# A two-layer gated cross-attention kernel: POOL's weight splitting among the attention's groups, constant matmuls in two waits for keys, and two norms moved on DVE

## The chip, the core and the metric

The kernel runs on one core of a Trainium2 chip. A core has five engines that run their own instruction streams and meet at semaphores: PE (TensorE, matmuls into PSUM banks), DVE (VectorE), ACT (ScalarE), POOL (GpSimd) and SP (SyncE, which here issues DMAs). TensorE's clock is granted at one of two levels, 1.2 or 2.4 GHz; the profile shows the granted clock as a share of the upper one. The metric is the device time of one execution in microseconds (us), lower is better.

## The reference

Two layers, each a cross-attention and a mixture-of-experts FFN with tanh-gated residuals, on x of 2 batches x 512 tokens x 128, and a context of 2 x 154 tokens x 128. Cut to what matters:

```python
x = x + tanh(g_xattn[0]) * attention0(layernorm(x), ctx)   # 16 heads of 64; q and k normalised per head
x = x + tanh(g_ffn[0]) * ffn0(layernorm(x))                # silu(x Wg), top 2 of 8 experts, capacity 160
x = x + tanh(g_xattn[1]) * attention1(ctx, ctx, layernorm(x))
x = x + tanh(g_ffn[1]) * ffn1(layernorm(x))                # top 1 of 8 experts, hidden 512, gelu

# attention0: q, k, v = x Wq, ctx Wk, ctx Wv; q, k = layernorm per head
#             out = softmax(q k^T / 8) v; out Wo + bo
# attention1: 16 heads of 8; f(z) = [exp(z), exp(-z)] of z = head W + b for q, k, v
#             out = softmax(f(q) f(k)^T / sqrt(128)) f(v); out Wfc^T + bfc
```

Here layernorm is over the last axis with eps 1e-5 and without scale or shift.

## The kernel before

Every engine's program is written out by hand, in order, with explicit semaphores; no scheduler moves anything. A wait holds everything behind it on its engine. Work that several places of the source share is in functions that take the engine as an argument.

**Projections.** Tokens lie in 8 tiles of 128. `JOBS` is the hand-written order of 12 jobs (4 of keys and values, 8 of queries), which PE (L1588 on), ACT, DVE and POOL all walk through. PE projects into pairs of banks (`project`, L1556). ACT squares (L1433) and DVE sums and normalises (L1071 for keys, L1079 for queries, with `s_km` and `s_qn` as signals). For keys, POOL writes a second copy (L1274 through `cast`, signal `s_km2`), and PE transposes them by groups of four heads in `keys_transposed(g)` (L1570), into banks 6 and 7. There are eight such groups, four for each batch; groups 0 and `NG` = 4 are the first of a batch. ACT then writes the transposed keys (L1466, L1470), queries as f16 (L1459), and POOL subtracts for the low halves (L1315, L1324). `busy(pe, bank, n)` (L351) issues n matmuls of constants into a bank, whose result nobody reads.

**First attention.** It runs in 8 groups of four heads (`attention_pe`, `attention_act`, `attention_dve`, `attention_pool`). For each group, PE makes scores for maxima (L382), DVE reads the maxima (L563), SP moves them as an extra row into the queries, and PE makes the shifted scores in five slots (L396, L401). ACT writes each slot's exps twice, as f32 `e32` and f16 `eh` (L538, L541), and POOL writes the difference `el` (L551), one piece per slot. PE sums and multiplies with the values (`summed`, `times_values`) once all five pieces of a group are there. `attention_pool` calls `beside(g)` behind each group; only g = 3 does something there, the bias of the output (L1331, L1333). PE projects the heads at the end (L453), DVE adds the residual (`residual`, L964), makes statistics and the norm (`ln_variance`, L980; `ln_scale`, L953 to L987). ACT makes the root between the two (`inverse`, L1412 and L1413) and copies the transposed norm.

**Splitting weights.** Behind the attention, POOL scales the FFN's gate and down weights and writes them as f16 high and low halves (L1350 to L1355), and zeroes the key blocks `kb` of the second attention (L1358), which lie where the first attention's keys `kT` lay. The signal `s_wg` tells PE that the halves are there, and SP that it may load the last FFN's expert weights over the staged ones.

**Second attention.** Eight groups again (`features_pe`, `features_dve`, `features_act`). PE makes scores for maxima (L635), DVE reads them (`features_max`, L764) and transposes them (L770), SP moves them into rows (L728), PE makes shifted scores (L647, L656), ACT exps, PE multiplies with values (L668, L673), DVE normalises (`weighted`, L775 to L780). The maxima of groups 0 and 1 come before the loop, ahead of the statistics and the norm of the second batch's tokens, `ln_variance(2, 1)` and `ln_scale(2, 1)`. Inside the loop `midway()` adds the first batch's residual when `it == GT - 3`, and `at_end()` makes that batch's last norm when `it == GT - 2`.

## Time and profile before

| | |
|---|---|
| median of 3 runs | 371.25 us |
| runs | 373.86, 369.6, 371.25 us |
| the profiled execution | 374.12 us, of which the span is 372.3 |
| busy: PE, DVE, ACT, POOL | 312.2, 253.3, 183.3, 163.3 us |
| mean granted TensorE clock | 0.904 |

The span is the time from the first to the last instruction of the one execution that the profiler recorded; the rest of its time lies around it. Busy times of engines overlap, so they don't add up to the span. In the views of the trace, "idle before it" names the instruction that released an engine from its wait.

### The profile page before, as it was taken

What the parts mean: (1) busy time and instruction counts of PE and PEld (TensorE: products, weight loads), DVE (VectorE), ACT (ScalarE), POOL (GpSimd) and SP (SyncE); (2) the same over time, 40 slices, a digit from 0 to 9 for tenths busy, and PEclk for the clock granted to TensorE, in tenths of its full rate; (3) what the DMA queues carried; (4) which work ended last, traced back from release to release, by engine and by line L of the source; (5) the groups of instructions that cost most, each with busy time, mean ns of one, the idle gap of its engine ahead of it and who ended that gap; (6) DMA issues with size and microseconds to landing.
All of it is one profiled execution on the core that took longest, in us unless ns stands there. A gap on an engine that the chain in (4) does not pass through costs nothing.

```text
span 372.3 us, 5935 instructions
## 1 busy us (share of the span) xinstructions
PE 312.2 (84%) x1987; PEld 159.5 (43%) x1987; DVE 253.3 (68%) x676; ACT 183.3 (49%) x368; POOL 163.3 (44%) x188
## 2 busy tenths in 40 slices
PE   0987997967899999999669999799999898057993
PEld 0433442434344444646544453333335264026881
DVE  5896779497477777438978997546666764405773
ACT  2353864761966666350169621245552712008991
POOL 4632754591855675569800100222233310620665
PEclk9996998755899999999998999699999996569996
DMA  7910000140000000000300000011212100154010
GB/s 235 300 47 0 0 3 0 15 169 2 1 2 2 0 3 0 2 2 3 114 0 2 1 0 3 1 57 57 62 58 70 46 0 2 71 150 107 24 34 5
DMA packets 13742, 15.35 MB, mean 41 GB/s; under 512 B 2944, under 2 KB 10123, under 8 KB 13584
## 3 DMA queue, kind: packets, MB, share of 16 engines
q1 hardware_dynamic: 12848, 13.38, 12.3%
q0 software_dynamic: 864, 1.58, 1.3%
q8 instruction: 17, 0.28, 0.3%
q14 instruction: 13, 0.11, 0.1%
HBM read 13.28 MB, written 4.01 MB: 46 GB/s over the span
## 4 chain that ended last, share of the span: by engine, by line
PE 48%; DVE 21%; issue 10%; POOL 9%; ACT 9%; DMA 2%; POOLq 0%; ACTq 0%; DVEq 0%
PE ps L635 7%; POOL el L551 6%; PE ps L1676 6%; PE ps L1556 4%; DVE e L987 2%; PE ps L622 2%; PE ps L1570 2%; PE ps L1724 2%; PE ps L1738 2%; PE ps L673 2%; PE ps L678 2%; PE ps L453 2%; PE ps L668 2%; PE ps L647 2%; PE ps L351 2%
## 5 line engine op out<-in xcount | busy, mean ns | idle before, releaser
L551 POOL TENSOR_TENSOR el<-e,eh 128x512 f16<-128x512 f32 x40 | 45.5, 1157 | 33.6 <-ACT eh L541 33.6
L764 DVE TENSOR_REDUCE qT<-ps 128x2 f32<-128x308 f32 x64 | 27.4, 470 | 21.6 <-PE ps L635 21.6
L538 ACT ACTIVATE e<-ps 128x512 f32<-128x512 f32 x40 | 24.6, 616 | 29.4 <-PE ps L401 14.9
L1379 POOL TENSOR_TENSOR big<-stage,big 128x512 f16<-128x512 f32 x16 | 18.6, 1182 | 44.1 <-ACT big L1517 44.1
L563 DVE TENSOR_REDUCE mx<-ps 128x2 f16<-128x308 f32 x64 | 27.8, 480 | 8.8 <-PE ps L382 8.3
L635 PE MATMUL ps<-kT,big 64*128 64x308 f32 x128 | 29.1, 486 | 2.3 <-DVE qT L764 2.2
L1395 POOL DMA_INDIRECT out<-work,ids_i x15 | 16.7, 1117 | 24.9 <-DVE work L1265 17.7
L1556 PE MATMUL ps<-stage,ctxT 128*128 128x512 f32 x48 | 24.9, 666 | 1.0 <-DVE work L1079 0.8
L1676 PE MATMUL ps<-big,work 128*128 128x512 f16 x96 | 22.8, 395 | 2.7 <-DVE work L1126 2.7
L541 ACT ACTIVATE eh<-ps 128x512 f16<-128x512 f32 x40 | 24.8, 620 | 0.0
L351 PE MATMUL ps<-ident 128*128 128x512 f16 x36 | 12.9, 487 | 13.7 <-issue 13.6
L1315 POOL TENSOR_TENSOR big<-work,big 128x252 f16<-128x252 f32 x32 | 20.3, 668 | 7.7 <-ACT big L1459 7.7
L396 PE MATMUL ps<-qT,kT 128*128 128x512 f16 x64 | 20.1, 404 | 4.0 <-ACT eh L541 4.0
L635 PEld LDWEIGHTS ps<-kT,big 64*128 64x128 f32 x128 | 12.9, 190 | 24.4 <-DVE qT L764 16.8
L1570 PE MATMUL ps<-ident,work 128*128 128x128 f32 x64 | 16.8, 322 | 6.3 <-POOL work L1274 5.0
L382 PE MATMUL ps<-kT,qT 128*128 128x154 f16 x128 | 17.0, 256 | 5.9 <-ACT qT L517 2.3
L1556 PE MATMUL ps<-stage,el 128*128 128x512 f32 x32 | 19.3, 733 | 0.2 <-DVE vc L1097 0.2
L1433 ACT ACTIVATE work<-ps 128x512 f32<-128x512 f32 x24 | 13.6, 592 | 10.8 <-PE ps L1556 10.8
L734 ACT ACTIVATE big<-ps,fbias,cols 128x512 f32<-128x512 f32 x8 | 6.2, 778 | 24.7 <-PE ps L622 24.7
L1538 ACT ACTIVATE stage<-ps,b1s 128x128 f32<-128x128 f32 x60 | 17.1, 367 | 1.7 <-PE ps L1724 1.6
L1570 PEld LDWEIGHTS ps<-ident,work 128*128 128x128 f32 x64 | 9.9, 155 | 18.7 <-issue 14.3
L816 ACT ACTIVATE e<-ps 128x512 f32<-128x512 f32 x6 | 3.6, 597 | 28.9 <-PE ps L808 28.9
(267 smaller groups left out, 717.9 us busy)
## 6 DMA issues: line engine op xcount, KB each, us to landing
stage<-w_in SPq DMA_DIRECT2D x16, 256.0 KB, 2.9
sorted_tokens<-unused_in SPq DMA_DIRECT2D x1, 1927.5 KB, 13.4
stage<-wdown_in SPq DMA_DIRECT2D x1, 1024.0 KB, 4.7
work<-sorted_tokens SPq DMA_DIRECT2D x3, 258.0 KB, 5.3
work<-sorted_tokens SPq DMA_DIRECT2D x3, 256.0 KB, 3.4
stage<-wk_in SPq DMA_DIRECT2D x1, 512.0 KB, 3.5
pay<-x_in SPq DMA_DIRECT2D x1, 512.0 KB, 7.9
stage<-wv_in SPq DMA_DIRECT2D x1, 512.0 KB, 8.7
```

Of the source, the lines that this page charges most:

```text
L351: pe.matmul(ps[:, bank, :], ident16[:], ident16[:].unsqueeze(1).to_broadcast([P, N // P, P]), start=True, stop=True)
L396: last = pe.matmul(ps[:, s_bank(n), :], kT[:, w, b, h, 0:KA], qT[:, g % 3, slot, :], start=(w == 0), stop=(w == 1))
L538: act.activation(e32[:, slot, :], ps[:, s_bank(i), :], ACT.Exp).then_inc(s_e, 1)
L541: act.activation(eh[:, it % 2, slot, :], ps[:, s_bank(i), :], ACT.Exp).then_inc(s_eh, 1)
L551: pool.tensor_tensor(el[:, g % 2, slot, :], e32[:, slot, :], eh[:, g % 2, slot, :], ALU.subtract).then_inc(s_el, 1)
L563: dve.tensor_reduce(mx0[:, g % 2, 2 * half:2 * half + 2, j], ps[:, half, 0:2 * M].rearrange("p (u m) -> p u m", u=2), AX.X, ALU.max).then_ ...
L635: pe.matmul(ps[:, max_bank(TB * g + t, u), 0:2 * M], qT1[lo:hi, g, t * P:t * P + P], kb[lo:hi, g, 2 * u:2 * u + 2, 0:M], start=True, stop= ...
L764: dve.tensor_reduce(mx1[:, g % 2, t, 2 * u:2 * u + 2], ps[:, max_bank(TB * g + t, u), 0:2 * M].rearrange("p (j m) -> p j m", j=2), AX.X, A ...
L1315: last = pool.tensor_tensor(qs[:, t, h:h + G, 1, 0:HD - 1], qn[:, t % 2, h:h + G, 0:HD - 1], qs[:, t, h:h + G, 0, 0:HD - 1], ALU.subtract)
L1556: pe.matmul(pair(n)[:, half, :], x, w[:, half * 512:half * 512 + 512], start=True, stop=True)\
L1570: last = pe.transpose(ps[:, 6 + j // 2, o:o + w], km[0:w, c, h0 + j].rearrange("p a d -> p (a d)"), ident[0:w, 0:w])
L1676: last = pe.matmul(ps[:, 2 * (t % 2) + u, :], hh0[:, c, a, t * P:(t + 1) * P], wds[:, w, c, u * 512:u * 512 + 512], start=(n == 0), stop=( ...
```

## The change

It has four parts. POOL's splitting of the weights and the zeroing of the key blocks move from behind the first attention into `beside(g)`: gate weights behind group 0, scaling of the down weights behind 1, their f16 copy behind 2, their low halves behind 4 and 5, and the zeroing of the first batch's key blocks behind 6; the second batch's follow the last group. The key blocks are now zeroed through the keys' own layout, one batch at a time. PE gets 4 matmuls of constants in front of key group 0 and 13 in front of group 4, and loses one behind each of four score tiles of group 1. On DVE the maxima of group 1 move behind the variance of the second batch. And the last norm of the first batch's tokens moves from `at_end` into `midway`, one group earlier.

```diff
@@ features_pe
             for t in range(TB):
                 scores_for_max(1, t)
-                busy(pe, 2, 1)
@@ features_dve
                 if it == GT - 3:
                     midway()
-                if it == GT - 2:
-                    at_end()
@@ vector
                 if t == T - 1:
                     features_max(dve, 0)
-                    features_max(dve, 1)
...
             last.then_inc(s_mv, 1)
             ln_variance(2, 1)
+            features_max(dve, 1)
             ln_scale(2, 1)
             def midway():
                 residual(1, 0)
                 ln_variance(3, 0)
+                ln_scale(3, 0)
-            features_dve(dve, link, midway, lambda: ln_scale(3, 0))
+            features_dve(dve, link, midway)
@@ gpsimd, beside0(g)
+                if g == 0:
+                    pool.wait_ge(dma["wgate"], 16)
+                    scaled(wgf)
+                    link(cast(wgs[:, 0, :], wgf))
+                    pool.tensor_tensor(wgs[:, 1, :], wgf, wgs[:, 0, :], ALU.subtract).then_inc(s_wg, 1)
+                if g == 1:
+                    pool.wait_ge(dma["wdown"], 16)
+                    scaled(wdf)
+                if g == 2:
+                    pool.wait_ge(s_qt, 2 * NG)
+                    link(cast(wd_hi, wdf))
+                if g in (4, 5):
+                    for a in (0, 512):
+                        a += 1024 * (g - 4)
+                        last = pool.tensor_tensor(wd_lo[:, a:a + 512], wdf[:, a:a + 512], wd_hi[:, a:a + 512], ALU.subtract)
+                    if g == 5:
+                        last.then_inc(s_wg, 1)
+                if g == 6:
+                    zeroed(0)
...
+            def scaled(w):
                 link(pool.tensor_scalar(w, w, WS, 0.0, ALU.mult, ALU.add))
...
+            def zeroed(b):
+                pool.wait_ge(s_s2, SL * NG * (b + 1))
+                pool.wait_ge(s_mx, 2 * G * NG * (b + 1))
+                for w in range(2):
+                    last = pool.memset(kT[:, w, b].rearrange("p h k -> p (h k)").bitcast(F32), 0.0)
+                link(last)
+            attention_pool(pool, beside0)
+            zeroed(1)
...
-            for i in range(0, GT, 2):
-                last = pool.memset(kb[:, i:i + 2].rearrange("p i j k -> p (i j k)"), 0.0)
-            link(last)
@@ tensor, keys_transposed(g)
+                if g == 0:
+                    pe.wait_ge(s_cst, 1)
+                    pe.wait_ge(s_km, 4)
+                    busy(pe, 7, 4)
+                if g == NG:
+                    busy(pe, 7, 8)
+                    pe.wait_ge(s_km, 7)
+                    busy(pe, 7, 5)
                 pe.wait_ge(s_km2, 2 * b + 2)
```

In the three places below a row gives the line, the instruction, the tile that it writes and those that it reads, and how often it stands there in a row. Lines after the change are up to 25 higher or 3 lower than before.

On POOL, from the last low halves of the projections to the zeroing of the key blocks, before:

```order
L1315 TENSOR_TENSOR big<-work,big 128x4x63 x4
L551 TENSOR_TENSOR el<-e,eh 128x512 x20
L1331 TENSOR_SCALAR obo<-rows,th 128x128
L1333 TENSOR_TENSOR pay<-pay,obo 128x8x128
L551 TENSOR_TENSOR el<-e,eh 128x512 x20
L1350 TENSOR_SCALAR wgs<-stage 128x256
L1351 TENSOR_SCALAR stage<-stage 128x256
L1354 TENSOR_TENSOR wgs<-stage,wgs 128x256
L1350 TENSOR_SCALAR big<-stage 128x2048
L1351 TENSOR_SCALAR stage<-stage 128x2048
L1354 TENSOR_TENSOR big<-stage,big 128x512 x4
L1358 MEMSET kT 128x1280 x4
```

The same place now, from the second group's el pieces on (five per group):

```order
L1363 TENSOR_SCALAR stage<-stage 128x2048
L551 TENSOR_TENSOR el<-e,eh 128x512 x5
L1272 TENSOR_SCALAR big<-stage 128x2048
L551 TENSOR_TENSOR el<-e,eh 128x512 x5
L1329 TENSOR_SCALAR obo<-rows,th 128x128
L1331 TENSOR_TENSOR pay<-pay,obo 128x8x128
L551 TENSOR_TENSOR el<-e,eh 128x512 x5
L1347 TENSOR_TENSOR big<-stage,big 128x512 x2
L551 TENSOR_TENSOR el<-e,eh 128x512 x5
L1347 TENSOR_TENSOR big<-stage,big 128x512 x2
L551 TENSOR_TENSOR el<-e,eh 128x512 x5
L1370 MEMSET kT 128x1280 x2
```

The splitting (`stage` to `big`) and half of the zeroing (`kT`) now stand between the groups' el pieces instead of behind the fortieth.

On DVE, before the second attention's loop, from the first maxima to the norm of the second batch's tokens, before:

```order
L764 TENSOR_REDUCE qT<-ps 128x2 x8
L770 STREAM_TRANSPOSE qT<-qT 128x128
L764 TENSOR_REDUCE qT<-ps 128x2 x8
L770 STREAM_TRANSPOSE qT<-qT 128x128
L1176 BN_STATS st<-pay 128x6
L1179 BN_AGGR mv<-st 128x2
L1188 TENSOR_TENSOR pay<-pay,work 128x128
L1189 BN_STATS st<-pay 128x6
L1192 BN_AGGR mv<-st 128x2 x2
L980 TENSOR_SCALAR lnv<-mv 128x4
L953 TENSOR_TENSOR lnv<-lnv 128x4
```

And now:

```order
L763 TENSOR_REDUCE qT<-ps 128x2 x8
L769 STREAM_TRANSPOSE qT<-qT 128x128
L1172 BN_STATS st<-pay 128x6
L1175 BN_AGGR mv<-st 128x2
L1184 TENSOR_TENSOR pay<-pay,work 128x128
L1185 BN_STATS st<-pay 128x6
L1188 BN_AGGR mv<-st 128x2 x2
L977 TENSOR_SCALAR lnv<-mv 128x4
L763 TENSOR_REDUCE qT<-ps 128x2 x8
L769 STREAM_TRANSPOSE qT<-qT 128x128
L950 TENSOR_TENSOR lnv<-lnv 128x4
```

The second eight reductions and their transpose moved from ahead of the statistics to between the variance (`lnv` from `mv`) and the first step of the scale.

On PE, around the first transposes of the second batch's keys (`work` with `ident`), now:

```order
L1573 MATMUL ps<-stage,ctxT 128x512 x6
L1573 MATMUL ps<-stage,el 128x512 x2
L1573 MATMUL ps<-stage,ctxT 128x512 x2
L1573 MATMUL ps<-stage,el 128x512 x2
L351 MATMUL ps<-ident 128x512 x13
L1595 MATMUL ps<-ident,work 128x128
L1595 MATMUL ps<-ident,work 128x32
```

The row of 13 is new there; all else stands as before, the projection ahead of it and the transposes behind.

## Rows read from the trace of the kernel before

**Rows 1.** PE's timeline: start us, us, instruction xcount, idle before it and its releaser.

```profile
27.10 1.98 PE L1556 MATMUL ps<-stage,el 128*128 128x512 f32 x4 [0.24 <-DVE vc L1097]
31.32 2.55 PE L1570 MATMUL ps<-ident,work 128*128 128x128 f32 x8 [2.23 <-POOL work L1274]
33.80 3.78 PE L1556 MATMUL ps<-stage,el 128*128 128x512 f32 x4
...
47.49 1.75 PE L1570 MATMUL ps<-ident,work 128*128 128x128 f32 x8
```

**Rows 2.** Windows: length, busy us (instructions) of each engine, granted clock, DMA.

```profile
31.00:31.50 0.50, 0.18 (x1) 0.14 (x1) 0.50 (x2) 0.00 (x0) 0.17 (x1) 0.92 0.00 0
```

**Rows 3.** The chain of waits in order of time: start us, us.

```profile
30.14 1.04 POOL work L1274
...
38.56 0.94 ACT big L1459
```

**Rows 4.** PE's timeline at the second batch's keys.

```profile
62.72 2.63 PE L1570 MATMUL ps<-ident,work 128*128 128x128 f32 x8 [2.78 <-POOL work L1274]
```

**Rows 5.** POOL's timeline in the attention.

```profile
109.97 3.39 POOL L551 TENSOR_TENSOR el<-e,eh 128x512 f16<-128x512 f32 x3 [0.74 <-ACT eh L541]
...
119.56 3.39 POOL L551 TENSOR_TENSOR el<-e,eh 128x512 f16<-128x512 f32 x3 [0.74 <-ACT eh L541]
124.77 1.16 POOL L551 TENSOR_TENSOR el<-e,eh 128x512 f16<-128x512 f32 x1 [1.82 <-ACT eh L541]
...
128.85 2.18 POOL L1333 TENSOR_TENSOR pay<-pay,obo 128x1024 f32<-128x1024 f32 x1
130.99 4.53 POOL L551 TENSOR_TENSOR el<-e,eh 128x512 f16<-128x512 f32 x4
```

**Rows 6.** POOL's timeline behind the attention.

```profile
170.61 1.90 POOL L1351 TENSOR_SCALAR stage<-stage 128x2048 f32<-128x2048 f32 x1
172.59 4.51 POOL L1354 TENSOR_TENSOR big<-stage,big 128x512 f16<-128x512 f32 x4
177.04 4.49 POOL L1358 MEMSET kT<- 128x1280 f32 x4
```

**Rows 7.** DVE's timeline behind the attention.

```profile
177.16 5.55 DVE L987 TENSOR_SCALAR e<-pay,mv,lnv 128x128 f32<-128x128 f32 x4
...
182.89 0.73 DVE L964 SCALAR_TENSOR_TENSOR pay<-ps,th,pay 128x512 f32<-128x512 f32 x1
```

**Rows 8.** DVE's timeline before the second attention.

```profile
226.25 0.86 DVE L764 TENSOR_REDUCE qT<-ps 128x2 f32<-128x308 f32 x2 [0.76 <-PE ps L635]
...
230.27 0.31 DVE L770 STREAM_TRANSPOSE qT<-qT 128x128 f32<-128x128 f32 x1
...
232.34 0.16 DVE L953 TENSOR_TENSOR lnv<-lnv 128x4 f32<-128x4 f32 x1 [0.51 <-ACT lnv L1413]
...
232.93 1.12 DVE L987 TENSOR_SCALAR e<-pay,mv,lnv 128x128 f32<-128x128 f32 x4
```

**Rows 9.** PE's timeline behind the attention.

```profile
172.44 7.31 PE L453 MATMUL ps<-stage,work 128*128 128x128 f32 x64
```

**Rows 10.** PE's timeline before the second attention.

```profile
234.49 1.17 PE L635 MATMUL ps<-kT,big 64*128 64x308 f32 x4 [1.98 <-DVE qT L764]
```

**Rows 11.** PE's timeline: matmuls with constants, two in a row and one.

```profile
185.00 0.60 PE L351 MATMUL ps<-ident 128*128 128x512 f16 x2
...
226.15 0.39 PE L351 MATMUL ps<-ident 128*128 128x512 f16 x1
```

**Rows 12.** Windows: PE runs only L1570's transposes here.

```profile
76.00:77.00 1.00, 1.00 (x4) 0.49 (x4) 0.97 (x2) 0.46 (x3) 1.00 (x3) 0.50 0.86 350
```

**Rows 13.** Windows: the second attention.

```profile
243.00:291.00 48.00, 48.00 (x240) 18.11 (x232) 30.50 (x75) 22.55 (x41) 13.64 (x12) 1.00 0.23 68
```

**Rows 14.** DVE's timeline near the second attention's end.

```profile
296.99 0.71 DVE L775 STREAM_TRANSPOSE qT<-ps 128x512 f32<-128x512 f32 x1
```

**Rows 15.** PE's timeline near the second attention's end.

```profile
297.76 1.06 PE L668 MATMUL ps<-el,va 128*32 128x512 f32 x8 [1.55 <-DVE qT L775]
```

More of the change, by code:

```diff
@@ L770, in features_max, with features_dve @@
             dve.transpose(mxT[:, g % 2, :], mx1[:, g % 2].rearrange("p t r -> p (t r)")).then_inc(s_mtb, 1)
-        def features_dve(dve, link, midway, at_end):
+        def features_dve(dve, link, midway):
             def weighted(g):
@@ L1334, in beside0 @@
                                        ALU.add).then_inc(s_bo, 1)
-            attention_pool(pool, beside0)
+                if g == 0:
[17 more added lines that the diff above has]
+                    zeroed(0)
             links = [0]
@@ L1342, in link @@
                 pool.wait_ge(s_pool, links[0])
-            pool.wait_ge(dma["wgate"], 16)
-            pool.wait_ge(dma["wdown"], 16)
-            pool.wait_ge(s_qt, 2 * GT)
             wd_hi, wd_lo = (wds[:, w].rearrange("p c n -> p (c n)") for w in range(2))
-            for w, hi, lo in ((wgf, wgs[:, 0, :], wgs[:, 1, :]), (wdf, wd_hi, wd_lo)):
-                pool.tensor_scalar(hi, w, WS, 0.0, ALU.mult, ALU.add)
+            def scaled(w):
                 link(pool.tensor_scalar(w, w, WS, 0.0, ALU.mult, ALU.add))
-                step = min(w.shape[-1], 512)
-                for a in range(0, w.shape[-1], step):
-                    last = pool.tensor_tensor(lo[:, a:a + step], w[:, a:a + step], hi[:, a:a + step], ALU.subtract)
-                last.then_inc(s_wg, 1)
+            def zeroed(b):
[6 more added lines that the diff above has]
+            zeroed(1)
             pool.wait_ge(s_pv, 3 * GT)
-            for i in range(0, GT, 2):
-                last = pool.memset(kb[:, i:i + 2].rearrange("p i j k -> p (i j k)"), 0.0)
-            link(last)
             pool.memset(vcb, 0.0).then_inc(s_kz, 1)
```

## Prediction, made before the change was run

> **What bounds the kernel now.** I read the page first, then the chain of waits in order of time, and then the timeline of each engine at the places that the change touches. No engine bounds the whole: the chain runs through PE almost everywhere, and leaves it where PE waits for DVE or POOL. So a change is worth what it takes out of those waits, as long as PE's own work is not late next. There are four places.
>
> At the keys of the first batch PE has no work for 2.23 us, waiting for POOL's copy of the keys [rows 1]. Inside 31.00 to 31.50 the granted clock then falls [rows 2], to 1.2 GHz, half of its upper level. What runs next is on the chain: the transposes take 2.55 us for eight records, where the same eight take 1.75 later at full clock, and the projection after them 3.78 us for four records [rows 1]; at full clock such four take 1.98, as at 27.10 [rows 1]. ACT sits behind PE here: its L1459 at 38.56 is the chain's next long piece [rows 3]. The second batch's keys repeat it: 2.78 us idle, then 2.63 us for the transposes [rows 4] and 3.78 for the projection again.
>
> In the attention, POOL writes five el pieces per group and idles before them: 0.74 us before a group's first three and 1.82 before the fourth [rows 5].
>
> Behind the attention POOL splits the FFN's weights and zeroes the key blocks, without a break [rows 6], and DVE pays for that in the first batch's norm: four L987 take 5.55 us there [rows 7], and 1.12 at 232.93, where POOL is still [rows 8]; each of the slow ones lasts about as long as one of POOL's memsets (4.49 / 4 = 1.12 [rows 6]). The residual of the second batch therefore starts at 182.89 [rows 7], though PE's L453, which it needs, ends at 172.44 + 7.31 = 179.75 [rows 9].
>
> Before the second attention DVE reads both first maxima, then makes the norm of the second batch, with 0.51 us of waiting for ACT and 1.12 us of L987 in it [rows 8], and PE stands 1.98 us until the third group's first maxima are read [rows 10].
>
> **The change part by part.** Durations are those of one profiled execution, 374.12 us (372.3 of it span). It stands 2.87 us above the median of 371.25, at the slow end of runs that reach from 369.6 to 373.86.
>
> *Matmuls with constants at the keys.* They add 4 matmuls in the first wait and 13 in the second. One shows 0.39 us, two 0.60 [rows 11], so each further one costs 0.21. In the first wait they start once DVE's second product is there, as POOL's copy does at 30.14 [rows 3], and end 0.39 + 3 x 0.21 = 1.0 us later, at 31.1 to 31.2; PE was released at 31.32. In the second, eight follow the projection at once and five more as soon as half of DVE's product is there: 0.39 + 12 x 0.21 = 2.9 us against a wait of 2.78, of which the drain of the last one overlaps the next load. Cost on the path: 0, at most 0.2. What they may bring is the clock. If it stays up, the first place gives 2.55 - 1.75 = 0.80 and 3.78 - 1.98 = 1.80, together 2.6 us; ACT's work between two projections is nearly as long as PE's, so I take 2.2. The second gives 2.63 - 1.75 = 0.88 and 1.80, together 2.7, of which I take 2.2 as well. Bounds for each: 0 (it falls nevertheless) and 2.7.
>
> Whether it stays is the weak point, more so at the first place: about 1.2 of PE's 2.23 us stay empty there, and transposes follow. At 76 to 77 us PE is busy with transposes all the time, and yet granted half of the clock [rows 12]. The Trainium skill (TensorE: Matmul & The Clock Gate, Part 4: PE-mode transpose) says that the full clock does not engage for PE's transposes; the trace agrees at 76 us, and by it the first place would bring nothing.
>
> *POOL's work among the groups.* It moves three small pieces behind group 0, one scaling of 1.90 us behind group 1 [rows 6], a copy of as many elements behind group 2, two subtractions (4.51 / 4 = 1.13 each) behind groups 4 and 5 each, and two memsets of 1.12 behind group 6 [rows 6]. Idle time that takes them without touching the fourth el piece: 0.74 + 1.82 = 2.56 us per group. The trace has the test: behind group 3 stand L1331 and L1333, which alone takes 2.18 us; the four el pieces that follow end at 130.99 + 4.53 = 135.52, so the fourth, 1.16 long, starts at 134.36, which is 9.59 after that of 124.77. That is the period of undisturbed groups too (119.56 - 109.97) [rows 5]. Everything moved is at most as long, so it costs 0. If that cover were gone, each group would grow by what is moved into it: 1.5 + 5 x about 2.1 = 12 us. The waits added to POOL's queue (loads, transposes and scores of the first batch) are for things that ended a group or more before; behind them stand el pieces, for which PE's sums wait.
>
> What it gives: POOL comes to the attention's end with two memsets (2.25 us) and the small ones left. Some DVE steps still meet these, till about 176, but L987 needs 1.12 instead of 5.55 us and ends near 177. Late next is PE's L453 at 179.75, so the residual moves from 182.89 to 179.8: 3.1 us. ACT, PE and the router behind it keep their distances. SP's wait for the split weights opens earlier too, so two experts' weights load some 25 us sooner; nobody waits for them there. Bounds: 2.0 (leftover memsets hold DVE to 181) and 3.1.
>
> *Norm between the first maxima.* It removes 4 matmuls and puts statistics and variance ahead of the second maxima, so ACT's root runs beside eight reductions. These start some 1.3 us later than at 226.25, but no longer wait for PE (0.76 us before the first pair [rows 8]): eight of 0.43 after 226.9 end at 230.3 and their transpose at 230.6, as before. Then only three short steps (0.16 each) and 1.12 us of norm follow, to 232.3, where L987 now ends at 232.93 + 1.12 = 234.05 [rows 8]. So the third group's reductions start 1.75 us earlier, and PE at 234.49 with them [rows 10]. From 243 to 291 PE has no gap [rows 13], so it lasts: 1.75 us. PE gives up filler here, so a fall of the clock behind it is about as likely as now. Bounds 1.2 and 3.5.
>
> *Norm of the last residual one group earlier.* Now L953 to L987 stand between two groups, ahead of the transpose at 296.99 [rows 14], and PE waits 1.55 us for that transpose [rows 15], of which 0.71 is the transpose itself. Moved up by one group, they run where DVE waits for PE anyway; they need 3 x 0.16 + 1.12 = 1.6 us [rows 8], and push the transpose that then follows by some 0.3 without effect. The transpose of 296.99 starts when PE's product is there: 1.55 - 0.71 = 0.84 less the semaphores, 0.7 us. Bounds 0.4 and 0.84.
>
> Sum: 2.2 + 2.2 + 3.1 + 1.75 + 0.7 = 9.95, so the profiled execution would have taken 364.2. For the median I take the three terms that need no clock whole (5.55) and two thirds of the clock's 4.4 (2.9), since runs differ in such falls and this one was slow: 371.25 - 8.45 = 362.8.
>
> **The rivals.** *The clock falls at the first keys all the same.* For it: rows 12, and 1.2 us left empty. Then 5.55 + 1.45 = 7.0 go: 364.3. *It falls at both keys*: 365.7; against it, 13 matmuls leave no hole in the second wait. *Slower: POOL becomes the bound of the groups.* If the moved pieces don't fit in the holes (el late, PE's sums late, exps late), 12 us come and 8.45 go: 374.8. It decides at 2.56 us per group; L1333 in rows 5 speaks against it. *The norm isn't what releases PE at 234.49*: if the rows of maxima that SP moves arrive late, 1.75 shrinks to 0.5 and the time is 364.0; nothing in the trace shows PE waiting for them there.
>
> **How the numbers follow.** Forecast as summed 0.45; clock lost at the first keys 0.28; at both 0.10; the norm's or POOL's part smaller than counted 0.11; slower by POOL 0.06. A measurement here can tell about 1% (3.7 us) from no change. The range reaches from 371.25 less 9.95 and less 2.5 more (the upper bounds of the terms), 358.8, to 367.5, which holds the clock lost at both places and 1.8 us of shortfall besides. Faster than 367.5: 0.86; within 1%: 0.08; slower: 0.06.
>
> **What would show it.** Projections of 1.98 us per four records behind both groups of constants at a granted clock of 1.00, or 3.78 if it fell. Groups of 9.59 us as before, with no idle PE before the sums. The residual of the second batch right behind L453's end. Less than 1 us of PE idle before the third maxima, and no wait of 1.5 us before the last group's products. The forecast is wrong if groups with POOL's pieces are longer than 9.6 us, or if another engine than those named takes up the time given back before 291.

## The result, and the profile after

| | before | after |
|---|---|---|
| median of the runs | 372.56 us (4 runs) | 362.04 us (4 runs) |
| lowest and highest | 369.6 to 375.02 us | 361.61 to 362.39 us |
| the profiled execution, and its span | 374.12 us, 372.3 | 361.61 us, 359.8 |
| mean granted TensorE clock | 0.904 | 0.92 |

The ratio is 0.9712, with a 95% interval of 0.9665 to 0.9759: the change takes 2.9% off. The forecast was 362.8 us in a range of 358.8 to 367.5.

Lines of the changed kernel stand up to 25 higher or 3 lower than before: L1556 is now L1573, L1570 is L1595, L987 is L984, L964 is L961, L764 is L763, L775 is L774.

First PE's timeline of the kernel after at both keys (start us, us, instruction xcount, idle before it and its releaser). It answers to [rows 1, 4].

```profile
30.68 1.02 PE L351 MATMUL ps<-ident 128*128 128x512 f16 x4 [0.51 <-DVE work L1068]
31.71 1.81 PE L1595 MATMUL ps<-ident,work 128*128 128x128 f32 x8
33.45 1.98 PE L1573 MATMUL ps<-stage,el 128*128 128x512 f32 x4
...
57.73 2.97 PE L351 MATMUL ps<-ident 128*128 128x512 f16 x13
60.57 1.80 PE L1595 MATMUL ps<-ident,work 128*128 128x128 f32 x8
62.30 1.98 PE L1573 MATMUL ps<-stage,el 128*128 128x512 f32 x4
```

Behind both groups of constants the transposes take 1.8 us and the projection 1.98. In the kernel before the transposes took 2.55 and 2.63 us, and the projection 3.78 both times; the second one is not in the rows above:

```profile
65.28 3.78 PE L1556 MATMUL ps<-stage,el 128*128 128x512 f32 x4
```

The windows of the same trace (length, busy us of each engine, granted clock, DMA) show the clock: full in 31.70 to 33.40, where eight transposes run, and low at other places.

```profile
31.70:33.40 1.70, 1.69 (x9) 1.08 (x8) 1.67 (x6) 0.00 (x0) 0.00 (x0) 1.00 0.00 0
22.50:26.00 3.50, 3.39 (x7) 1.72 (x7) 3.46 (x11) 1.81 (x5) 0.02 (x1) 0.51 0.01 2
70.70:90.70 20.00, 15.26 (x86) 8.50 (x86) 14.30 (x29) 9.12 (x15) 11.74 (x18) 0.50 0.16 63
180.00:182.50 2.50, 2.50 (x10) 1.35 (x7) 1.29 (x2) 0.74 (x2) 0.00 (x0) 0.50 0.00 0
190.00:194.00 4.00, 4.00 (x46) 2.11 (x45) 3.30 (x13) 3.89 (x6) 0.00 (x0) 0.60 0.02 4
236.00:243.00 7.00, 7.00 (x32) 2.56 (x34) 5.26 (x13) 4.04 (x7) 2.24 (x2) 1.00 0.21 73
```

POOL's timeline in the attention answers to [rows 5]: the scaling stands between two groups, and the fourth el piece starts 9.59 us after that of the group ahead (119.72 - 110.13), as before.

```profile
104.15 1.90 POOL L1363 TENSOR_SCALAR stage<-stage 128x2048 f32<-128x2048 f32 x1
106.13 3.39 POOL L551 TENSOR_TENSOR el<-e,eh 128x512 f16<-128x512 f32 x3
110.13 1.15 POOL L551 TENSOR_TENSOR el<-e,eh 128x512 f16<-128x512 f32 x1 [0.61 <-ACT eh L541]
112.62 1.15 POOL L551 TENSOR_TENSOR el<-e,eh 128x512 f16<-128x512 f32 x1 [1.33 <-ACT eh L541]
...
119.72 1.16 POOL L551 TENSOR_TENSOR el<-e,eh 128x512 f16<-128x512 f32 x1 [0.61 <-ACT eh L541]
```

Behind the attention, PE's and DVE's timelines answer to [rows 7, 9]. The norm takes 1.48 instead of 5.55 us, and the residual starts right behind L453's end (167.39 + 7.31 = 174.70).

```profile
167.39 7.31 PE L453 MATMUL ps<-stage,work 128*128 128x128 f32 x64
```

```profile
169.75 1.48 DVE L984 TENSOR_SCALAR e<-pay,mv,lnv 128x128 f32<-128x128 f32 x4
...
174.74 0.75 DVE L961 SCALAR_TENSOR_TENSOR pay<-ps,th,pay 128x512 f32<-128x512 f32 x1 [3.50 <-PE ps L453]
```

Before the second attention, DVE's timeline and then PE's answer to [rows 8, 10], and PE's last row to [rows 15].

```profile
219.92 3.17 DVE L763 TENSOR_REDUCE qT<-ps 128x2 f32<-128x308 f32 x8
...
223.90 1.12 DVE L984 TENSOR_SCALAR e<-pay,mv,lnv 128x128 f32<-128x128 f32 x4
224.94 0.85 DVE L763 TENSOR_REDUCE qT<-ps 128x2 f32<-128x308 f32 x2
```

```profile
214.35 3.36 PE L635 MATMUL ps<-kT,big 64*128 64x308 f32 x16
...
225.46 1.17 PE L635 MATMUL ps<-kT,big 64*128 64x308 f32 x4
...
230.71 1.14 PE L647 MATMUL ps<-big,kT 32*128 32x512 f32 x8
...
285.09 1.06 PE L668 MATMUL ps<-el,va 128*32 128x512 f32 x8 [0.81 <-DVE qT L774]
```

Two more starts of the kernel before, of the first score tiles and of the first shifted scores behind the third maxima, let the two traces be laid side by side there too:

```profile
221.08 3.36 PE L635 MATMUL ps<-kT,big 64*128 64x308 f32 x16
...
242.26 1.51 PE L647 MATMUL ps<-big,kT 32*128 32x512 f32 x8
```

Where the 12.5 us between the two spans come from (start before less start after, and what each stretch adds):

| up to | before | after | lead | gained in the stretch |
|---|---|---|---|---|
| first key transposes | 31.32 | 31.71 | -0.39 | -0.39 |
| second key transposes | 62.72 | 60.57 | 2.15 | 2.54 |
| last L453 | 172.44 | 167.39 | 5.05 | 2.90 |
| residual of the second batch | 182.89 | 174.74 | 8.15 | 3.10 |
| first score tiles L635 | 221.08 | 214.35 | 6.73 | -1.42 |
| third score tiles | 234.49 | 225.46 | 9.03 | 2.30 |
| shifted scores L647 behind them | 242.26 | 230.71 | 11.55 | 2.52 |
| last group's products L668 | 297.76 | 285.09 | 12.67 | 1.12 |
| end of the span | 372.3 | 359.8 | 12.5 | -0.17 |

So each of the five terms is there; two more lines are not in the prediction's sum: 1.42 us are given back between the residual and the score tiles, and 2.52 us are gained behind the third maxima, where the clock now stays up. The last line is small by chance. From these last products to the end of the span, a part that no experiment below edits, the 14 profiled executions take 73.98 to 76.47 us (74.54 and 74.71 in this pair). So what an edit is worth is read below from the stretch that it touches, and whole times are compared as medians.

### The profile page after: what moved, and what is told of

Its sections match the earlier page's. It is cut to its first block, busy times and chain, and to the rows that moved or that the text cites. A ratio compares the mean times of both kernels' runs of the same rounds, so it can differ in the third digit from the quotient of the medians.

```text
span 359.8 us, 5963 instructions
## 1 busy us (share of the span) xinstructions
PE 307.8 (86%) x2000; PEld 159.0 (44%) x2000; DVE 247.0 (69%) x676; ACT 182.4 (51%) x368; POOL 162.8 (45%) x188
## 3 DMA queue, kind: packets, MB, share of 16 engines
q0 software_dynamic: 864, 1.58, 1.3%
## 4 chain that ended last, share of the span: by engine, by line
PE 43%; DVE 8%; POOL 6%; issue 6%; ACT 4%; DMA 1%; POOLq 0%; ACTq 0%; DVEq 0%
PE ps L1701 6%; PE ps L635 5%; POOL el L551 4%; PE ps L453 4%; PE ps L673 2%; PE ps L1749 2%; PE ps L647 2%; PE ps L668 2%; PE ps L1763 2%; DVE qT L763 2%; PE ps L678 2%; PE ps L656 2%; PE ps L622 2%; PE ps L351 2%; PE ps L446 1%
## 5 line engine op out<-in xcount | busy, mean ns | idle before, releaser
L538 ACT ACTIVATE e<-ps 128x512 f32<-128x512 f32 x40 | 24.8, 619 | 29.3 <-PE ps L401 14.9
L763 DVE TENSOR_REDUCE qT<-ps 128x2 f32<-128x308 f32 x64 | 26.9, 469 | 17.6 <-PE ps L635 17.6
L635 PE MATMUL ps<-kT,big 64*128 64x308 f32 x128 | 27.8, 467 | 1.1 <-DVE qT L763 0.8
L351 PE MATMUL ps<-ident 128*128 128x512 f16 x49 | 15.4, 459 | 14.1 <-issue 13.5
L1573 PE MATMUL ps<-stage,ctxT 128*128 128x512 f32 x48 | 23.9, 642 | 1.6 <-DVE work L1076 1.2
L1701 PE MATMUL ps<-big,work 128*128 128x512 f16 x96 | 22.8, 394 | 2.4 <-DVE work L1123 2.4
L635 PEld LDWEIGHTS ps<-kT,big 64*128 64x128 f32 x128 | 13.0, 184 | 22.8 <-DVE qT L763 15.6
L1388 POOL TENSOR_TENSOR pay<-pay,work 128x128 f32<-128x128 f32 x7 | 3.0, 435 | 38.5 <-DVE work L1164 38.5
L382 PEld LDWEIGHTS ps<-kT,qT 128*128 128x128 f16 x128 | 9.9, 104 | 16.8 <-ACT qT L517 5.9
L1405 POOL DMA_INDIRECT sorted_tokens<-pay,slots_i x8 | 7.9, 988 | 20.6 <-DVE slots_i L1221 18.5
L1573 PE MATMUL ps<-stage,el 128*128 128x512 f32 x32 | 16.8, 649 | 0.1
```

Of the source, the lines that this page charges most:

```text
L351: pe.matmul(ps[:, bank, :], ident16[:], ident16[:].unsqueeze(1).to_broadcast([P, N // P, P]), start=True, stop=True)
L382: last = pe.matmul(ps[:, half, u * M:u * M + M], qT[:, g % 3, j, t * P:t * P + P], kT[:, 0, b, h, 0:M], start=True, stop=True)
L538: act.activation(e32[:, slot, :], ps[:, s_bank(i), :], ACT.Exp).then_inc(s_e, 1)
L635: pe.matmul(ps[:, max_bank(TB * g + t, u), 0:2 * M], qT1[lo:hi, g, t * P:t * P + P], kb[lo:hi, g, 2 * u:2 * u + 2, 0:M], start=True, stop= ...
L763: dve.tensor_reduce(mx1[:, g % 2, t, 2 * u:2 * u + 2], ps[:, max_bank(TB * g + t, u), 0:2 * M].rearrange("p (j m) -> p j m", j=2), AX.X, A ...
L1573: pe.matmul(pair(n)[:, half, :], x, w[:, half * 512:half * 512 + 512], start=True, stop=True)\
```

## The experiments

All ratios are against the kernel before, run on the same chip in turn. One profiled execution of each was read beside its times.

### Each part by itself

The four kernels are the kernel before with one part of the diff each. *Constants alone* and *POOL alone* take the parts word for word. *Maxima alone* is

```diff
             for t in range(TB):
                 scores_for_max(1, t)
-                busy(pe, 2, 1)
...
-                    features_max(dve, 1)
...
             ln_variance(2, 1)
+            features_max(dve, 1)
             ln_scale(2, 1)
```

and *last norm alone* moves `ln_scale(3, 0)` from `at_end` into `midway`.

> The kernel before with only the 17 matmuls of constants at the two key groups. Theory (an empty PE makes the clock fall, and the constants keep it up at both places): the transposes take 1.75 to 1.81 and the projections behind them 1.98 us per four records at both places at a granted clock of 1.00, and the span is 4.5 to 5.0 us shorter, time about 367. Rival (the fall is only put off to work soon behind): one of the two places shows 3.78 us projections or a new stretch below 0.6 appears within 20 us behind it, and less than 3 us is left of the gain.

> The kernel before with only POOL's splitting and zeroing moved among the groups. Theory: the attention's groups keep their 9.59 us, the four L987-like norm steps behind it take about 1.1 to 1.5 instead of 5.55 us, the second batch's residual starts right behind the end of PE's projection of the heads, and the time falls by 3 us, less up to 1.5 if the clock falls at the router afterwards. Rival (DVE's slow norm was hidden, the router behind it waits for something else): residual earlier, time within 1 us of before. Second rival (POOL bounds the groups): groups of 9.7 us or more, time the same or longer.

> The kernel before with only the second eight reductions behind the variance and without the four constants behind the score tiles. Theory (both the order and the clock): PE's third score tiles start 2.3 us earlier against the first maxima, the granted clock stays at 1.00 where it was 0.52 for 7 us before, and together 4 to 5 us go. Rival 1 (the clock is a matter of chance there, only the order counts): 1.75 to 2.3 us go, and a stretch at about 0.5 still shows within 10 us behind the third maxima. Rival 2 (the missing constants make the clock fall sooner): less than 1.5 us.

> The kernel before with only the first batch's last norm one group earlier. Theory: PE's wait of 1.55 us before the last group's products becomes about 0.8, and the span after it is 0.7 us shorter, which the times (some 0.5 us of uncertainty) hardly show. Rival: the norm in its new place delays a weighted group that PE or ACT waits for, and nothing is gained (0 to 0.5 us longer).

| kernel | median, us | before, us | ratio, 95% interval |
|---|---|---|---|
| constants alone | 369.54 (10 runs) | 372.72 (25 runs) | 0.9915, 0.988 to 0.995 |
| POOL alone | 370.63 (10) | 372.72 | 0.995, 0.9906 to 0.9994 |
| maxima alone | 367.48 (4) | 372.72 | 0.9898, 0.9823 to 0.9972 |
| last norm alone | 371.5 (10) | 372.72 | 0.9976, 0.9935 to 1.0018 |

The product of the four ratios is 0.974, near the whole change's 0.9712. So the parts add up as far as these times can tell: the intervals of the four together leave about 1% (3.7 us) open, and a smaller dependence of one part on another would not show. The last norm's interval holds 1, so its time alone shows nothing; its trace does, as expected: PE's wait before the last products is 0.81 us, as with the whole change.

```profile
295.39 1.07 PE L668 MATMUL ps<-el,va 128*32 128x512 f32 x8 [0.81 <-DVE qT L775]
```

*Constants alone*, PE's timeline: both places keep the clock, and the places that this part doesn't touch are unchanged, the 1.97 us of waiting before the third score tiles and the low clock behind it (0.57 from 231 to 239) included. The time fell by 3.2 us where 4.5 to 5 was expected; the kernel before doesn't lose as much in each of its executions as in the one whose rows were read (the numbers are in the part on the prediction).

```profile
31.96 1.80 PE L1578 MATMUL ps<-ident,work 128*128 128x128 f32 x8
33.70 1.98 PE L1556 MATMUL ps<-stage,el 128*128 128x512 f32 x4
...
60.81 1.80 PE L1578 MATMUL ps<-ident,work 128*128 128x128 f32 x8
62.55 1.99 PE L1556 MATMUL ps<-stage,el 128*128 128x512 f32 x4
...
230.01 1.17 PE L635 MATMUL ps<-kT,big 64*128 64x308 f32 x4 [1.97 <-DVE qT L764]
```

*POOL alone*, DVE's timeline: the norm falls to 1.48 us, and the residual waits for PE. From the start of L453 to the first score tiles this execution takes 216.79 - 171.19 = 45.60 us, against 221.08 - 172.44 = 48.64 before: 3.04 us, so the gain reaches the second attention, and the rival that the router waits for something else falls. (Each of the two executions has a stretch of low clock at the router, at different places: 184 to 190 us here, 195 to 199 before. The 3.04 us hold that difference too.) The median fell by 2.1 us; this execution took 1.5 us more than the one before behind the last products, a part that isn't edited.

```profile
173.54 1.48 DVE L987 TENSOR_SCALAR e<-pay,mv,lnv 128x128 f32<-128x128 f32 x4
...
178.53 0.75 DVE L964 SCALAR_TENSOR_TENSOR pay<-ps,th,pay 128x512 f32<-128x512 f32 x1 [3.50 <-PE ps L453]
```

*Maxima alone*, windows: no low clock from 230 to 237, where [rows 10] stand in a stretch at half of it. From the first score tiles to the third it takes 228.30 - 217.18 = 11.12 us against 13.41 before, 2.29 less, and 5.25 on to L647 (233.55) against 7.77, another 2.52: the two numbers of the whole change.

```profile
228.30 1.17 PE L635 MATMUL ps<-kT,big 64*128 64x308 f32 x4
...
233.55 1.14 PE L647 MATMUL ps<-big,kT 32*128 32x512 f32 x8
```

### Order or missing constants

This kernel moves the second maxima and keeps the four constants behind the score tiles.

> The kernel before with only the second eight reductions behind the variance; the four constants behind the score tiles stay. Theory (the order frees PE, and with PE's long wait gone the clock stays up): PE waits less than 0.5 us before its third score tiles, they start about 2 us earlier, the projections' clock aside a stretch of 7 us at 0.5 behind them is gone, and 4 to 5 us go altogether, as with both edits. Rival (the constants between the tiles held the reductions and made the difference): 1.3 us or less is gained at the third tiles, and the stretch at 0.5 stays.

368.71 us against 372.37 (ratio 0.9892, 0.9849 to 0.9935). From the first score tiles (219.91) to the third it takes 11.58 us, 1.83 less than before, and from there 5.25 to L647 as without the constants; the granted clock is 1.00 from 232 to 243. So the order does nearly all of it, the clock included; in these two traces leaving the constants out adds 0.46 us. The rival falls.

```profile
231.49 1.17 PE L635 MATMUL ps<-kT,big 64*128 64x308 f32 x4
...
236.74 1.14 PE L647 MATMUL ps<-big,kT 32*128 32x512 f32 x8
```

### The first four constants taken out again

```diff
-                if g == 0:
-                    pe.wait_ge(s_cst, 1)
-                    pe.wait_ge(s_km, 4)
-                    busy(pe, 7, 4)
```

> The changed kernel without the four matmuls of constants at the first key group; the thirteen at the second stay. Theory (each place holds its own clock): PE waits about 2 us empty there, the clock falls as in the kernel before, the transposes behind take about 2.5 and the projection 3.78 us, and the time is 2.2 to 2.6 us above that of the changed kernel, about 364.4. Rival (the first place would have kept its clock anyway, the thirteen do the work): the same as the changed kernel within 0.5 us, 362.

364.94 us (363.94 to 365.47), ratio 0.9803 (0.9753 to 0.9853), 2.9 us above the changed kernel's first median of 362.04 and 2.3 above the 362.68 of its second, both taken on other chips. The clock falls behind the empty wait (0.53 from 32.9 to 36.5), and the second place keeps its 1.98. Each place holds its own clock; the rival falls. But the first place doesn't explain all of the 2.9 us: from the first key transposes to the second this execution takes 61.75 - 31.31 = 30.44 us, against 60.57 - 31.71 = 28.86, so 1.58. Another 1.56 us are lost behind the last products (76.27 against 74.71), where nothing was edited.

```profile
31.31 1.77 PE L1591 MATMUL ps<-ident,work 128*128 128x128 f32 x8 [1.55 <-POOL work L1272]
33.02 3.67 PE L1573 MATMUL ps<-stage,el 128*128 128x512 f32 x4
```

### POOL's moved work doubled

Behind three groups the moved step is done a second time with the same values: the scaling once more by 1, the f16 copy twice, the zeroing twice.

```diff
                     scaled(wdf)
+                    link(pool.tensor_scalar(wdf, wdf, 1.0, 0.0, ALU.mult, ALU.add))
...
                     link(cast(wd_hi, wdf))
+                    link(cast(wd_hi, wdf))
...
                 link(last)
+                if b == 0:
+                    for w in range(2):
+                        last = pool.memset(kT[:, w, b].rearrange("p h k -> p (h k)").bitcast(F32), 0.0)
+                    link(last)
```

> The changed kernel with POOL's added work doubled behind three groups: the scaling behind group 1 (a second one, by 1), the f16 copy behind group 2 and the zeroing behind group 6, each done twice with the same values, 1.9 to 2.25 us more each. Theory (POOL's idle time of about 2.5 us per group is all that there is, and PE's sums wait for the fourth and fifth piece): each such group grows by what does not fit, 3.8 - 2.6 = 1.2, 1.2 and 4.5 - 2.6 = 1.9 us, 4.3 us in all, time about 366.5, and groups of 10.8 to 11.5 us there. Rival (PE's sums have slack behind the el pieces, or the next group's pieces catch up): less than 1.5 us in all. Other end: all the added 6 us show.

362.21 us (359.76 to 363.82), ratio 0.9717: nothing is lost. POOL's timeline shows why:

```profile
106.95 5.66 POOL L551 TENSOR_TENSOR el<-e,eh 128x512 f16<-128x512 f32 x5
112.57 3.88 POOL L1272 TENSOR_SCALAR big<-stage 128x2048 f16<-128x2048 f32 x2
116.53 5.66 POOL L551 TENSOR_TENSOR el<-e,eh 128x512 f16<-128x512 f32 x5
```

Five el pieces now run without a break and still fit: 116.53 - 106.95 = 9.58. PE needs all five, so only the fifth has to be on time, and the 1.33 us that it waited for ACT are room as well. (ACT also waits for each piece before it writes that slot for the next group; here the late fourth piece cost nothing.) The theory's limit was wrong: a group of 9.59 us has 9.59 - 5.66 = 3.9 us of room, and the limit of 2.56 us left out the wait before the fifth piece.

### What made the first batch's norm slow

The zeroing of the second batch's key blocks, which runs behind the attention, is done six times:

```diff
             zeroed(1)
+            for n in range(5):
+                zeroed(1)
```

> The changed kernel with the zeroing of the second batch's key blocks done six times instead of once, ten memsets of 1.12 us more, so that POOL is busy until about 175 us and no transfer is added. Theory (POOL at work is what made the first batch's norm slow in the kernel before, not the loads that ran there as well): the short steps before the norm take up to 1.1 us each, the four norm steps up to 5.5 us instead of 1.48, the residual of the second batch starts 2 to 4 us behind the end of PE's projection of the heads, and the time is 2 to 3.5 us longer, about 365. Rival (the loads of the experts' weights slowed the norm): norm 1.5 us, residual right behind the projection, 362.

362.87 us (360.7 to 366.71), ratio 0.969: no longer than the changed kernel in the median. Neither the theory's 365 us nor the rival's norm of 1.5 us came. Two of the six runs took 366.45 and 366.71, which the profile, taken of one of 362.06, doesn't explain. POOL's and DVE's timelines:

```profile
163.31 14.07 POOL L1370 MEMSET kT<- 128x1280 f32 x12
```

```profile
170.96 0.16 DVE L951 SCALAR_TENSOR_TENSOR lnv<-lnv 128x4 f32<-128x4 f32 x1
171.16 0.16 DVE L952 SCALAR_TENSOR_TENSOR lnv<-lnv 128x4 f32<-128x4 f32 x1
171.36 2.60 DVE L984 TENSOR_SCALAR e<-pay,mv,lnv 128x128 f32<-128x128 f32 x4
```

The short steps of the kernel before:

```profile
174.92 1.08 DVE L954 SCALAR_TENSOR_TENSOR lnv<-lnv 128x4 f32<-128x4 f32 x1
176.04 1.08 DVE L955 SCALAR_TENSOR_TENSOR lnv<-lnv 128x4 f32<-128x4 f32 x1
```

The theory was right in kind and wrong in size. Beside memsets alone, with no loads, the norm's four steps take 2.60 instead of 1.48 us (1.08 to 1.28 each, in overlapping pairs), but the short steps ahead keep their 0.16, and 2.60 is hidden behind L453. In the kernel before, the short steps took 0.60, 1.08 and 1.08 beside POOL's four subtractions (L1354, which read two tiles), and two overlapping norm steps lasted 4.45 and 4.25 us, from 177.16 to 181.6, just as long as its four memsets in a row (177.04 to 181.53 in [rows 6]). Windows of the kernel before:

```profile
177.50:178.00 0.50, 0.50 (x7) 0.50 (x6) 0.50 (x2) 0.00 (x0) 0.50 (x1) 1.00 0.00 0
178.00:181.50 3.50, 1.75 (x16) 1.55 (x14) 3.50 (x2) 0.00 (x0) 3.50 (x4) 1.00 0.88 291
```

The loads of the experts' weights run from 178 on (0.88 of the DMA engines' time), yet a norm step that started at 177.16 and takes 0.34 elsewhere was already held by then with the DMA share at 0.00. That speaks for the memsets as the start of it. But of the 4.07 us by which the norm was slower (5.55 - 1.48), the experiment brings back 1.12 (2.60 - 1.48). Why one step was held through all four memsets there, and for one or so here, where POOL waits for itself after each pair, was not tried apart, and a part of the loads in the rest is not excluded. The change took away both, since the loads, too, now run earlier.

### Full clock at more places

The low clock from 70 to 90 us was left by the change. The next kernel adds constants there, and the last key transposes now stand behind the wait for the queries' norms:

```diff
             def scores_for_max(g, j):
                 i, b, h = where(g, j)
+                if i < 8:
+                    pe.wait_ge(s_kf, GT)
+                    busy(pe, 6, (3, 4, 3, 2, 3, 1, 3, 2)[i])
...
-            keys_transposed(GT - 1)
             pe.wait_ge(s_qn, 2 * T - 4)
+            busy(pe, 4, 5)
+            keys_transposed(GT - 1)
```

> The changed kernel with more matmuls of constants: five in PE's wait before the last key transposes, and one to four before each of the first eight score tiles for maxima, where the changed kernel still shows 20 us at half of the clock (70 to 90 us). Theory (the low clock lengthens the chain there as it did at the keys): the clock stays at 1.00, transposes take 1.75 instead of 2.65 us and the score tiles 0.44 instead of 0.7, and 2 to 4 us go, time about 359. Rival (that stretch waits for DVE and ACT, and PE's slower matmuls are hidden): the clock stays up and less than 1 us goes, 361.5 to 362. Slower: the constants overfill the waits and delay the score tiles, 363 or more.

360.38 us (358.16 to 361.98), ratio 0.9668 (0.9602 to 0.9734), 1.7 us below the changed kernel's 362.04; intervals overlap, so the time alone shows nothing. The clock is at 1.00 from 70 to 92, and from the first transposes of the second keys to the first scores it takes 86.40 - 62.01 = 24.39 us, against 86.77 - 60.57 = 26.20: 1.8 us, between the 2 to 4 of the theory and the less than 1 of the rival. So 20 us at half clock cost only 1.8 there; in the changed kernel all of PE's waits from 75 to 87 us end with a step of DVE or ACT, which speaks for these two as the bound of most of it. But the same execution lost the clock at the *first* keys, four constants and all (0.68 from 31.7 to 37):

```profile
30.68 1.02 PE L351 MATMUL ps<-ident 128*128 128x512 f16 x4 [1.12 <-DVE work L1071]
31.71 2.07 PE L1598 MATMUL ps<-ident,work 128*128 128x128 f32 x8
33.70 3.26 PE L1576 MATMUL ps<-stage,el 128*128 128x512 f32 x4
```

The last four kernels ran side by side: the changed kernel again, the one with the zeroing above, one with constants at the router as well, and one with more of them near 20 and 30 us.

> The changed kernel once more, beside the versions below. Theory (the granted clock falls at different places from one execution to the next, since what PE leaves empty near 20 and 30 us is close to what makes it fall): the time is again 360 to 363.5; the second keys, the score tiles at 225 and the groups look the same to 0.1 us, while the place of the low clock ahead of 40 us need not be the same. Rival (each execution has its falls at the same places): a low stretch at 22 to 26 us again and none at 31 to 37.

362.68 us (361.29 to 363.15), ratio 0.97 (0.9651 to 0.9749). In this execution no clock is lost from 20 to 40 us, neither at 22 nor at 31: the places do differ from one execution to the next, as the theory had it. The stretches that were named agree to 0.1 us: the second keys (3.55 us to the next transposes both times), the score tiles to the third (11.11 and 11.12), and from there to L647 (5.25 both times).

```diff
             pe.wait_ge(s_mv, ln_count(1, 1))
-            busy(pe, 7, 2)
+            busy(pe, 7, 6)
...
             key_features(1)
+            pe.wait_ge(s_gm, 1)
+            busy(pe, 4, 10)
```

> The changed kernel with the matmuls of constants at the attention's start of the run before and, besides, four more in the wait of the second batch's norm behind the attention (two there before) and ten in the wait ahead of the first FFN's down projection. Theory (a low clock costs at the router too, about 1.4 us of the 4 gained ahead of it): no granted clock below 0.9 between 175 and 195 us, and 1 to 1.5 us less than with the start alone, about 359. Rival (the router waits for DVE and ACT): the clock stays up and nothing goes, 360.4.

357.35 us (356.68 to 359.96), ratio 0.9579 (0.9526 to 0.9631). It beats both kernels, the changed one by 1.2% going by the two ratios, and by 1.5% (5.3 us) going by the medians on the same chip. The router's stretch keeps its clock (PE's timeline, and 1.00 in the window from 175 to 195):

```profile
177.06 1.46 PE L1663 MATMUL ps<-el,wgs 128*128 128x512 f16 x6
...
187.05 9.22 PE L1707 MATMUL ps<-big,work 128*128 128x512 f16 x42
```

From L453's start to L1701's second piece (L1707 here) it takes 187.05 - 164.99 = 22.06 us, against 191.21 - 167.39 = 23.82 with the change alone: 1.76 us. That second piece itself starts at a low clock in the changed kernel (0.60 from 190 to 194), so the gain grows behind it: to the first score tiles of the second attention it takes 209.24 - 164.99 = 44.25 us, against 214.35 - 167.39 = 46.96, which makes 2.71 us. That is more than the 1 to 1.5 expected, and more than the 1.42 that the change gave back, since the kernel before loses some of its clock there too.

```diff
                 if (what, i) == ("v", 1):
                     pe.wait_ge(s_coc, 1)
+                    busy(pe, 7, 4)
                     ln_pe(pe, 0, 0)
...
                 if g == 0:
-                    busy(pe, 7, 4)
+                    busy(pe, 7, 6)
```

> The version before with four more matmuls of constants ahead of the first norm's transposes (20 us) and six instead of four at the first keys. Theory (the two waits near 20 and 30 us are what let the clock fall there): no granted clock below 0.9 ahead of 290 us, another 1 to 1.5 us less, 357.5 to 358, and less spread between executions. Rival (the clock falls there whatever fills the waits): a low stretch of 3 us again at 22 or at 32, and the same time as the version before.

358.06 us (357.05 to 360.02), ratio 0.9594 (0.9543 to 0.9645): no better, and no less spread. Its execution keeps the clock from 20 to 70 us, but loses some at 74 to 78 (0.57), and reaches the last L453 at 165.03, the version before at 164.99 although that one was at 0.58 from 22 to 26. So the theory fell in its price: the low clock at 22 to 26 costs nothing that can be seen, since PE waits for DVE behind it, and then waits less (0.51 us before the constants in the changed kernel, 1.12 in the execution of *changed again* without that stretch). From the first norm's transposes (L805) to the first key transposes the first takes 31.71 - 21.36 = 10.35 us and the second 31.46 - 21.10 = 10.36.

## Why the prediction was right, point by point

**First keys, 2.2 us: 2.54 in the compared executions.** The mechanism held: transposes 1.81, projection 1.98, at granted clock 1.00. The constants cost nothing on the path: the 0.39 us by which this execution is late at the transposes were there ahead of them (0.48 at the first norm's transposes, 21.36 against 20.88). What was put down as the weak point is real all the same. Of the eight profiled kernels with four or more constants there, two lost the clock behind them (2.07 and 3.26 us above, 2.04 and 3.29 in the kernel with the zeroing); of the six without, five lost it. The rival "the clock falls at the first keys all the same" had 0.28, and is what some executions do. The transposes at half of the clock in [rows 12] were read as speaking for it. But those stand behind a wait of 1.26 us for ACT (L1570 at 75.42), and in the trace after eight transposes run at 1.00 from 31.70 to 33.40 behind a PE that was at work: such a row of them need not bring the clock down. The Trainium skill (TensorE: Matmul & The Clock Gate, Part 4: PE-mode transpose) has it that the full clock does not engage for transposes. That window disagrees with it if it is read as ruling out transposes at full clock; whether transposes alone can raise a low clock, no run here shows.

**Second keys, 2.2: 2.59 of the 2.90 us** that are gained up to the last L453, by the starts of these transposes and of the next (68.86 - 62.72 = 6.14 us before, 64.12 - 60.57 = 3.55 after). All nine profiled kernels with the thirteen constants kept the clock at the transposes and the projection behind them, and all five without lost it.

What the two places are worth is less than this pair shows. From the first key transposes to the second, kernels that kept the clock take 28.8 to 28.9 us; those that lost it 30.3 to 30.4, or 31.4 to 31.5 as the kernel before did in the execution read for the prediction. The means are 30.51 us for the six without constants there and 29.21 for the eight with them, so 1.3 us. From the second transposes to the next, the five without take 4.47 to 6.14 us, 5.22 in the mean, against 3.55: 1.7 us. Together that is 3.0, next to the 3.2 us of *constants alone* and the 2.9 that the prediction put into its median.

**POOL among the groups, 3.1: 3.10 at the residual.** The cover was enough, and the period stayed at 9.59. Two statements on the way were wrong. The norm's slow steps did not each last one memset: two of them lasted four. And the slower rival's limit of 2.56 us per group should have been 3.9, which makes that rival less likely than its 0.06. That it was POOL's work and not the loads beside it that made the norm slow is shown for a part only (above); the term doesn't depend on it, since both moved. In this pair 1.42 of the 3.10 is given back at the router, where the clock fell twice; *POOL alone* kept 3.04.

**Norm between the first maxima, 1.75: 2.30, and 2.52 more from the clock.** This is the term of the sum that was mis-sized. 0.55 us of it is small: the constants taken out let the reductions end earlier (0.46 by *order alone* against *maxima alone*). The larger part is the sentence that a fall of the clock was "about as likely as now". It is not: the four profiled kernels in the old order lost the clock behind their 1.98 us of waiting, and the ten in the new order, where PE waits 0.2 us, kept it. The upper bound of 3.5 us was too low; 4.8 was measured.

**Last norm, 0.7: 0.74** (1.55 - 0.81).

**The sum and the median.** The sum of 9.95 became 12.5, by the 2.5 us of clock behind the third maxima; the other differences (the table's -0.39, -1.42 and -0.17 on one side, 0.34, 0.70, 0.55 and 0.42 above the terms on the other) nearly cancel. The discount of the clock's part for the median was sound, since executions lose it for different lengths: the first projection behind the second keys took 3.78 us in the kernel before, and 3.65, 3.29, 3.68 and 2.97 in the four other profiled kernels without constants there. The base moved as well: 371.25 was the median of three runs, 25 runs gave 372.72. So the forecast of 362.8 lay close to 362.04 with a gain that was taken about 2 us too small from a base that was about 1.3 us too low: that it came within 0.8 us is in part luck. The range has a slip: the upper bounds of the five terms add up to 12.84, 2.9 us above the sum and not 2.5, so its lower end would have been 358.4; nothing hangs on it.

## What to carry to other kernels

A wait on PE ahead of work that is on the path can cost twice, the wait itself and the half clock behind it (here behind waits of 1.12 to 2.78 us, not every time), so both belong into the sum wherever such a wait is removed, made, or filled with constants. One profiled execution shows one draw of such falls; what a fill is worth in the median is read from several. Room on an engine among periodic work is the period less its work, up to the last piece that somebody waits for, and not the idle time ahead of one piece. Before a stretch of low clock is filled, see what waits behind it: 20 us of it cost 1.8 us at the attention's start, and the 4 us from 22 to 26 nothing that was seen.

## What the runs showed of the hardware

DVE's short steps on two tiles in memory (128x4) took 1.08 us each beside POOL's subtractions and 0.16 beside its memsets, while the norm's steps (128x128 by scalars, 0.34 us elsewhere) took 1.08 to 1.28 and up to 4.45 us beside memsets. The Trainium skill (SBUF — State Buffer, Who interferes with whom) says that a DVE instruction with two inputs in SBUF contends with a GpSimd instruction that reads SBUF, not with one that only writes it; the short steps agree. By the same section a `tensor_scalar` can contend with GpSimd too, when it runs in a mode that uses two ports; the norm's steps are of that kind, but no run here shows in which mode they ran. It also says that a transfer never contends with a compute engine. The step that was held at 177.5 to 178.0 with no transfer under way doesn't contradict that, and no run here tests it. That the loser is held for one whole instruction of the other engine agrees with the 1.08 us beside subtractions of 1.16, and with another short step of the kernel before: L955 at 18.60 took 1.76 us, up to the end of POOL's L1302 (18.43 + 1.90), and 0.17 in the trace after, where the two don't meet. The 4.45 us beside four memsets go beyond it.

Of the granted clock: at the keys it fell behind every empty wait of 1.34 to 2.78 us but one (2.23 us, in *maxima alone*), and behind 1.12 us of waiting with four constants after it in two of four executions. Of two executions of the same kernel, one had a stretch of low clock ahead of 40 us (0.51 from 22.5 to 26) and the other none.
